# Seven PSUM banks for the scores of the last batch, and four early transposes between the stages of an attention and mixture-of-experts kernel

## The edit

From unit 5 of the last batch on, scores and side tasks rotate over seven banks: the four of the ring and the three of the maxima. Between the steps of the last output, TensorE also transposes chunks 0 to 3 of the next stage into ring banks 0 to 2; VectorE copies chunks 0, 2 and 3 and ScalarE chunk 1 into a tile that both blocks share. The second block starts its transposes with chunk 4.

```diff
+DEEP_UNIT = 5
+SOONER = 4
...
+    DEEP_FROM = len(RING) * (BATCH - 1) + exp_place[GROUP * DEEP_UNIT]
+    DEEP = [(DEEP_FROM + i) % RING_BANKS for i in range(RING_BANKS)] + list(range(RING_BANKS, RING_BANKS + BANKS))
+
+    def bank_no(n):
+
+        return n % RING_BANKS if n < DEEP_FROM else DEEP[(n - DEEP_FROM) % len(DEEP)]
...
         batches(body)
         pv(BATCH - 1, 1, UNITS - 1)
+        def sooner_T(k):
+
+            pe.wait_ge(first_normed, k + 1)
+            if k >= SPARE_BANK:
+                pe.wait_ge(sooner_rd, k - SPARE_BANK + 1)
+            for t in range(ST):
+                mm = nc.tensor.transpose(ring_ps[:, k % SPARE_BANK, t * P:(t + 1) * P], z[:, k * ST + t, 0:E], ident[:, :])
+            mm.then_inc(sooner_wr, 1)
+
         pe.wait_ge(misc_rd, end)
+        sooner_T(0)
         t_norm(BATCH - 1, 1, spare_bank)
+        sooner_T(1)
         pe.wait_ge(misc_rd, end + 1)
         t_outT(1, spare_bank)
+        sooner_T(2)
         pe.wait_ge(misc_rd, end + 2)
         t_proj(spare_bank)
+        sooner_T(3)
...
         e_raw(BATCH - 1, 1, end)
-
+        act.wait_ge(sooner_wr, 2)
+        nc.scalar.copy(x1T_sooner[:, 1, :], ring_ps[:, 1, :])
         e_outT(end + 1, spare_bank)
...
+        def keep_sooner(k):
+            dve.wait_ge(sooner_wr, k + 1)
+            nc.vector.tensor_copy(x1T_sooner[:, k, :], ring_ps[:, k % SPARE_BANK, :]).then_inc(sooner_rd, 1)
...
         batches(body)
+        keep_sooner(0)
         invert(end, spare_bank)
         normalise(BATCH - 1, 1, 1, spare_bank)
         first_norm(BATCH - 2)
+        keep_sooner(2)
+        keep_sooner(3)
...
-        for k in range(CHUNKS):
+        for k in range(SOONER, CHUNKS):
             chunk_T(k)
             g = (k - WAYS) // WAYS
             if g >= 0 and k % WAYS == 0:
                 router(g)
```

More of the change, by code:

```diff
@@ L37, with attention @@
 UNITS = NG * ST
+DEEP_UNIT = 5
+SOONER = 4
 EPS = 1e-5
 TWO_ONES = 1.0 + 0x3F80 / 2.0 ** 23
-def attention(nc, ctx, block, x_dram, wqkv_dram, wout_dram, xT_dram, ident, ident_dram, z, moments, rstd, attn_last, w_r, early_loads, choice_rows, zero):
+def attention(nc, ctx, block, x_dram, wqkv_dram, wout_dram, xT_dram, ident, ident_dram, z, moments, rstd, attn_last, w_r, early_loads, choice_rows, zero, x1T_sooner):
     def sb(name, shape, dt):
@@ L128, in attention @@
     rstd_done = sem("rstd_done")
+    first_normed = sem("first_normed")
+    sooner_wr = sem("sooner_wr")
+    sooner_rd = sem("sooner_rd")
     x_tok = x_dram.rearrange("b (t p) e -> b p t e", p=P)
@@ L164, in attention, with bank_at @@
     task_place = {i: p for p, (kind, i) in enumerate(RING) if kind == "misc"}
+    DEEP_FROM = len(RING) * (BATCH - 1) + exp_place[GROUP * DEEP_UNIT]
+    DEEP = [(DEEP_FROM + i) % RING_BANKS for i in range(RING_BANKS)] + list(range(RING_BANKS, RING_BANKS + BANKS))
+    def bank_no(n):
+        return n % RING_BANKS if n < DEEP_FROM else DEEP[(n - DEEP_FROM) % len(DEEP)]
+    def bank_at(b, place):
+        no = bank_no(len(RING) * b + place)
+        return ring_ps[:, no, :] if no < RING_BANKS else max_ps[:, no - RING_BANKS, :]
     def exp_bank(b, n):
-        return ring_ps[:, (len(RING) * b + exp_place[n]) % RING_BANKS, :]
+        return bank_at(b, exp_place[n])
     def task_bank(b, u):
-        return ring_ps[:, (len(RING) * b + task_place[u]) % RING_BANKS, :]
+        return bank_at(b, task_place[u])
+    spare_bank = ring_ps[:, SPARE_BANK, :]
     def first_bank(n):
         return ring_ps[:, (SPARE_BANK - n) % RING_BANKS, :]
-    spare_bank = ring_ps[:, SPARE_BANK, :]
     def last_in_bank(b, place):
[L179 to L183, removed]
+        n = len(RING) * b + place
+        for m in range(n - 1, max(n - 3 * len(DEEP), 0) - 1, -1):
+            of, (kind, i) = m // len(RING), RING[m % len(RING)]
+            if bank_no(m) == bank_no(n) and (kind == "exp" or has(TASK[i], of)):
                 return kind, of, i
-            place -= RING_BANKS
-        return None, 0, 0
+        return "max" if bank_no(n) >= RING_BANKS else None, 0, 0
     def before_bank(n):
@@ L400, in claim @@
                 pe.wait_ge(misc_rd, tasks_before(of, i) + 1)
+            elif kind == "max":
+                pe.wait_ge(max_done, TILES_B * BATCH)
             else:
@@ L750, in first_norm @@
             for t in range(b * ST, (b + 1) * ST):
-                nc.vector.tensor_scalar(z[:, t, 0:E], z[:, t, 0:E], moments[:, t, 0:1], rstd[:, t:t + 1], ALU.subtract, ALU.mult)
+                last = nc.vector.tensor_scalar(z[:, t, 0:E], z[:, t, 0:E], moments[:, t, 0:1], rstd[:, t:t + 1],
+                                               ALU.subtract, ALU.mult)
+            last.then_inc(first_normed, 1)
+        def keep_sooner(k):
+            dve.wait_ge(sooner_wr, k + 1)
+            nc.vector.tensor_copy(x1T_sooner[:, k, :], ring_ps[:, k % SPARE_BANK, :]).then_inc(sooner_rd, 1)
         def keep_moments(b):
@@ L876, with feed_forward @@
 NORM_TILES = ST // 2
-def feed_forward(nc, ctx, block, w, ident, z, moments, rstd, attn_last, w_r, fw1, fb1, sum_rows, out_dram):
+def feed_forward(nc, ctx, block, w, ident, z, moments, rstd, attn_last, w_r, fw1, fb1, sum_rows, out_dram, x1T_sooner):
     def sb(name, shape, dt=F32):
@@ L910, in feed_forward @@
     ones = sb("ones_bf", [P, P], BF16)
-    x1T = sb("x1T", [P, CHUNKS, S])
+    x1T_rest = sb("x1T_rest", [P, CHUNKS - SOONER, S])
     hidden = [sb(f"hidden{i}", [P, FC, S]) for i in range(2)]
@@ L1012, in tiles_of, with x1T @@
         return slice(k * ST, (k + 1) * ST)
+    def x1T(k):
+        return x1T_sooner[:, k, :] if k < SOONER else x1T_rest[:, k - SOONER, :]
     def loaded(k, c):
-        return x1T[:, 2 * (k % RING_LOADS) + c, :].rearrange("p (t e) -> p t e", t=ST)
+        return x1T(2 * (k % RING_LOADS) + c).rearrange("p (t e) -> p t e", t=ST)
     @block.sync
@@ L1102, in chunk_T @@
             pe.wait_ge(x1_ready, k + 1)
-            if k > 1:
-                pe.wait_ge(tr_rd, k - 1)
+            if k > SOONER + 1:
+                pe.wait_ge(tr_rd, k - SOONER - 1)
             for t in range(ST):
@@ L1109, in router @@
         def router(g):
-            pe.wait_ge(tr_rd, g * WAYS + WAYS)
+            if g * WAYS + WAYS > SOONER:
+                pe.wait_ge(tr_rd, g * WAYS + WAYS - SOONER)
             for j in range(WAYS):
-                mm = nc.tensor.matmul(logit_ps[VW * j:VW * (j + 1), :], w_r[:, :], x1T[:, g * WAYS + j, :],
+                mm = nc.tensor.matmul(logit_ps[VW * j:VW * (j + 1), :], w_r[:, :], x1T(g * WAYS + j),
                                       start=True, stop=True)
@@ L1142, in layer1 @@
                 pe.wait_ge(h_rd, FC * (place(k) - 1) + f + 1)
-            nc.tensor.matmul(h_ps[:, f, :], fw1[:, f * P:(f + 1) * P], x1T[:, k, :], start=True, stop=True).then_inc(h_wr, 1)
+            nc.tensor.matmul(h_ps[:, f, :], fw1[:, f * P:(f + 1) * P], x1T(k), start=True, stop=True).then_inc(h_wr, 1)
         def layer2(k, t):
@@ L1196, in rows_T @@
             if e >= 2:
-                pe.wait_ge(tr_rd, CHUNKS + e - 1)
+                pe.wait_ge(tr_rd, CHUNKS - SOONER + e - 1)
             for tile, first, n, at in pieces_of(e):
@@ L1221, in _ @@
                 rows_T(e + 1)
-            pe.wait_ge(tr_rd, CHUNKS + e + 1)
+            pe.wait_ge(tr_rd, CHUNKS - SOONER + e + 1)
             for f in range(FC):
@@ L1244, in keep_x1T @@
         def keep_x1T(k):
-            act.wait_ge(tr_wr, k + 1)
-            nc.scalar.copy(x1T[:, k, :], tr_x[k % 2][:, :]).then_inc(tr_rd, 1)
+            act.wait_ge(tr_wr, k - SOONER + 1)
+            nc.scalar.copy(x1T(k), tr_x[k % 2][:, :]).then_inc(tr_rd, 1)
         def keep_router(g):
@@ L1300, in keep_T @@
         def keep_T(e):
-            act.wait_ge(tr_wr, CHUNKS + e + 1)
+            act.wait_ge(tr_wr, CHUNKS - SOONER + e + 1)
             if e >= 2:
@@ L1544, in program @@
           nc.sbuf_tensor("ident", [P, P], F32) as ident, nc.sbuf_tensor("zero_row", [P, E], F32) as zero,
-          nc.sbuf_tensor("w_r", [P, VW], F32) as w_r,
+          nc.sbuf_tensor("w_r", [P, VW], F32) as w_r, nc.sbuf_tensor("x1T_sooner", [P, SOONER, S], F32) as x1T_sooner,
           nc.sbuf_tensor("fw1_sb", [P, FF], F32) as fw1, nc.sbuf_tensor("fb1_sb", [P, FC], F32) as fb1):
@@ L1551, in program @@
             attention(nc, ctx, block, x, w_qkv, w_out, w["xT"], ident, w["ident"], z, moments, rstd, attn_last, w_r,
-                      ((w_r[:, 0:EXP], w["Wr"]), (fw1[:, :], w["fw1"]), (fb1[:, :], w["fb1"])), choice_rows, zero)
+                      ((w_r[:, 0:EXP], w["Wr"]), (fw1[:, :], w["fw1"]), (fb1[:, :], w["fb1"])), choice_rows, zero, x1T_sooner)
             nc.disable_value_cache = False
@@ L1555, in program @@
             block = ctx.enter_context(nc.Block())
-            feed_forward(nc, ctx, block, w, ident, z, moments, rstd, attn_last, w_r, fw1, fb1, sum_rows, out)
+            feed_forward(nc, ctx, block, w, ident, z, moments, rstd, attn_last, w_r, fw1, fb1, sum_rows, out, x1T_sooner)
```

## What the kernel has to compute

```python
# attention
qkv = jnp.einsum('bse,ef->bsf', x, w_qkv)            # q, k, v: b, 16 heads, 512, 8
scores = jnp.einsum('bhsd,bhtd->bhst', q, k) * scale
attn = jax.nn.softmax(scores, axis=-1)
out = jnp.einsum('bhst,bhtd->bhsd', attn, v)
x = _layernorm(x + jnp.einsum('bse,ef->bsf', out, w_out))
# feed forward: top 2 of 8 experts, 320 places for each; tokens that overflow use the fallback y_fb
probs = jax.nn.softmax(xf @ Wr, axis=-1)
scores, experts = jax.lax.top_k(probs, TOP_K)
y_fb = jax.nn.gelu(xf @ fw1 + fb1, approximate=False) @ fw2 + fb2
for e in range(N_EXPERTS):
    ...
    h = jax.nn.gelu(xf[idx] @ W1[e] + b1[e], approximate=False)
    y_e = h @ W2[e] + b2[e]
    y = y.at[idx].add(y_e * (w_e[idx] * valid)[:, None])
x = _layernorm(x + y)
```

## The kernel as it stood

| what | value |
|---|---|
| time, median of 3 executions | 1009.9 us (1007.58 to 1010.37) |
| profiled execution, its own time | 1008.22 us |
| its span in the profile | 1006.2 us |
| TensorE, VectorE, ScalarE busy | 953.1, 871.3, 706.1 us |
| exponentials (L585), mean of one | 601 ns, x1024 |
| row maxima out of PSUM (L700), mean of one, 128x512 | 679 ns, x1024 |
| last batch's last exponential ends | about 798.8 us |
| second block's first instruction | 805.67 us |
| granted TensorE clock, mean | 0.971 of full speed |

### Profiler output for the unedited kernel

How to read it: one execution, slowest core, us unless ns; L and a number is a source line. 1 busy time by engine, 2 the same in 40 slices (tenths; PEclk the granted TensorE clock), 3 DMA queues, 4 the chain that set the end, 5 groups by cost and what they waited for, 6 DMA issues and landing times. The chain is left out here.

```text
span 1006.2 us, 18753 instructions
## 1 busy us (share of the span) xinstructions
PE 953.1 (95%) x6840; PEld 362.2 (36%) x6840; DVE 871.3 (87%) x1905; ACT 706.1 (70%) x1394; POOL 248.9 (25%) x272
## 2 busy tenths in 40 slices
PE   3969999999999999999999999999999889999993
PEld 1112323232333323332323333232322246678673
DVE  5969999999898999999999989999998479927697
ACT  2048878788787888787788878787878675344455
POOL 3002031322313030313122230303011000066376
PEclk8579999999999999999999999999999999999997
DMA  5743536355454635353545546353501070421475
GB/s 160 205 78 117 117 117 137 121 114 158 119 137 112 148 120 118 117 118 119 135 136 110 153 116 151 116 131 117 107 23 34 1 213 13 167 50 41 143 216 163
DMA packets 105084, 119.99 MB, mean 119 GB/s; under 512 B 14304, under 2 KB 85344, under 8 KB 104992
## 3 DMA queue, kind: packets, MB, share of 16 engines
q1 hardware_dynamic: 101008, 110.51, 40.9%
q0 software_dynamic: 2480, 6.64, 2.7%
q10 hardware_dynamic: 1504, 1.64, 0.5%
HBM read 61.86 MB, written 56.10 MB: 117 GB/s over the span
## 5 line engine op out<-in xcount | busy, mean ns | idle before, releaser
L700 DVE TENSOR_REDUCE neg_max<-max_ps 128x1 f32<-128x512 f32 x1024 | 650.1, 679 | 60.4 <-PE max_ps L455 54.1
L585 ACT ACTIVATE probs<-ring_ps 128x512 f32<-128x512 f32 x1024 | 540.4, 601 | 150.6 <-PE ring_ps L473 150.4
L455 PE MATMUL max_ps<-k_main,q_main 64*128 64x512 bf16 x1024 | 379.0, 393 | 12.3 <-DMA q_main<-qk_rows 11.0
L473 PE MATMUL ring_ps<-q_tail,k_tail 64*128 64x512 bf16 x1024 | 318.0, 378 | 9.1 <-DMA q_tail<-max_part 9.1
L463 PE MATMUL ring_ps<-q_main,k_main 64*128 64x512 bf16 x1024 | 308.7, 381 | 1.7 <-ACT probs L585 1.2
L484 PE MATMUL pv_ps<-probs,v_ones 128*32 128x512 f32 x2048 | 272.8, 605 | 0.8 <-ACT probs L585 0.8
L463 PEld LDWEIGHTS ring_ps<-q_main,k_main 64*128 64x128 bf16 x1024 | 70.0, 94 | 270.9 <-ACT probs L585 223.9
L455 PEld LDWEIGHTS max_ps<-k_main,q_main 64*128 64x128 bf16 x1024 | 95.8, 94 | 133.7 <-DVE neg_max L700 80.2
L473 PEld LDWEIGHTS ring_ps<-q_tail,k_tail 64*128 64x128 bf16 x1024 | 95.1, 95 | 25.3 <-DMA q_tail<-max_part 9.6
L365 POOL TENSOR_TENSOR z_stage<-z,attn_out 128x512 f32<-128x512 f32 x15 | 19.4, 1295 | 296.8 <-issue 274.4
L484 PEld LDWEIGHTS pv_ps<-probs,v_ones 128*32 128x32 f32 x2048 | 40.3, 108 | 79.5 <-ACT probs L585 49.0
(11 more groups left out here) (181 smaller groups left out, 814.0 us busy)
## 6 DMA issues: line engine op xcount, KB each, us to landing
qk_rows<-part SPq DMA_DIRECT2D x93, 384.0 KB, 3.3
q_main<-qk_rows SPq DMA_DIRECT2D x62, 256.0 KB
k_main<-qk_rows SPq DMA_DIRECT2D x62, 256.0 KB
sum_rows<-zero_row SPq DMA_DIRECT2D x16, 512.0 KB, 3.4
x1T<-sum_rows SPq DMA_DIRECT2D x32, 256.0 KB, 3.5
x_rows<-z SPq DMA_DIRECT2D x16, 272.0 KB, 3.4
z<-in_L_attn_x SPq DMA_DIRECT2D x16, 256.0 KB, 8.6
out<-y_fb SPq DMA_DIRECT2D x16, 256.0 KB, 2.5
```

Of the source, the lines that this page charges most:

```text
L455: nc.tensor.matmul(max_ps[:, n % BANKS, :], q_main[c][rows, pair, t * P:(t + 1) * P], k_main[c][rows, pair, :], start=True, stop=True).the ...
L473: nc.tensor.matmul(exp_bank(b, n), k_tail[c][rows_of(j % 2), 2 * g + j // 2, t * P:(t + 1) * P], q_tail[c][rows_of(j % 2), 2 * g + j // 2, ...
L585: nc.scalar.activation(probs[u % 2][:, j, :], exp_bank(b, n), ACT.Exp, scale=SCALE).then_inc(exp_done, 1)
L700: nc.vector.tensor_reduce(neg_max[pair // HP][:, parity_of(slot), pair % HP, t:t + 1], max_ps[:, n % BANKS, :], AX.X, ALU.max, negate=True ...
```

## On the chip

About level: a run takes 0.26% less time than it did.

The changed kernel took 1006.14 us (median of 11 executions, 1003.56 to 1008.47) against 1007.9 us for the kernel before beside it (11 executions, 1005.53 to 1011.16). The ratio is 0.9974, with a 95% interval of 0.9962 to 0.9986: faster by 0.26%, or 2.6 us. The ratio comes from all executions of both kernels and is not that of the two medians, which are 1.8 us apart; where this text says that a kernel took so many us less, it goes by the ratio. One execution of the kernel before in the later comparison, of 1088.53 us at a mean clock of 0.833, is left out of the ratios. The profiled execution took 1006.23 us, with a span of 1004.3 us.

A forecast was written before the change was run, and what follows sets the result against it. Once the maxima are gone, the prediction took ScalarE, with short gaps, to bound the last batch. Its terms, -3.7 + 0.7 - 0.1 = -3.1 us from 1009.9, gave 1006.8 us, range 1004.6 to 1009.2.

The forecast's parts named there:

- The banks: Last batch: seven banks let the next unit's scores start right behind pv, removing about 3.7 of ScalarE's 4.4 us of waits.
- The case in which pv holds the scores back: Last batch: pv, not the banks, delays scores; gaps stay, only the later meeting counts, 1010.6 us; no chance of its own.
- The later meeting of the engines: Between the blocks: VectorE's copy of the last early transpose ends near 806.15 us, so the blocks meet 0.7 us later.
- The second block's start: Routing work: logits of group 0 ready some 3 us sooner, but VectorE's norm of the last batch limits the gain to 0.1 us.
- TensorE's lead: Second block: TensorE gets ahead, then waits for VectorE at the ranks and one-hot products, whose places are fixed; no cost counted.

The follow-up runs named there:

- the later comparison: Banks alone, early transposes alone, changed kernel with its wait filled, and changed kernel again, on one chip beside 31 executions of the kernel before, median 1010.48 us.

## Review

### Why the prediction was right in its total and wrong in one step

The forecast was 1006.8 us, 3.1 us less than 1009.9 us; measured were 1006.14 us and, by the ratio to the kernel before beside it, 2.6 us less (1.4 to 3.8). The main cause of the gain is that the scores of the last batch rotate over seven PSUM banks in place of four: that change alone, without the early transposes, took 3.8 us off. One effect that was set to nothing, TensorE's longer wait in the second block, had a price of 1.6 to 2.9 us. (A batch is 16 units of four score tiles each. "The last batch's stretch" below runs from ScalarE's last copy of row maxima, in unit 4, to its copy of the last result out of PSUM.)

**The banks: right, sized a little too high.** I said that with four banks the next unit's last scores wait for this unit's exponentials, and that seven banks would take 3.7 of ScalarE's 4.4 us of waits. The last batch's stretch fell from 29.6 to 26.2 us in every trace with seven banks, five of five: 3.4 us. ScalarE's waits for scores in it fell from 4.4 to 1.4 us. With only the banks changed the ratio was 0.9962 (0.9951 to 0.9974), 3.8 us less than the kernel before. That is as much as the whole change gained in the same comparison (3.5 us), and it settles the main cause. The case in which pv holds the scores back, my way to a slower kernel, did not come: with seven banks the scores start right behind pv.

**The later meeting of the engines: right, 0.5 and not 0.7 us.** I said that the copy of the last early transpose would end last and let the two blocks meet later. The fourth early transpose can start only behind the output product, and VectorE's copy of it ends last. The four transposes flow into the product's end, though: they were done 0.44 us behind it, where I had added their full 0.66 us. The copy took 0.69 us, as taken from the row maxima.

**The second block's start: 0.4 and not 0.1 us.** I said that VectorE's layer norm of the last batch, and not the router's logits, would set the start of the routing work. It does: the work began as the norm ended. The routing work began 6.1 us into the block where it had taken 6.45. About 0.1 us of that is the wait for the logits, 0.2 us a shorter wait for the constants' load.

**TensorE's lead: this step was wrong.** With four chunks already transposed, I wrote, TensorE gets ahead and then waits for VectorE at the rank products (small products that number the tokens of each expert), and I gave that no price, since their places are fixed. The waiting is right: 3.7 us idle in place of 1.3. But the granted clock was 0.56 to 0.69 on average over the products behind it, at whose ends VectorE waits. The stretch from the first to the third rank product took 5.4 to 6.7 us in place of 3.8, which is 1.6 to 2.9 us on the chain. With three unused products in that wait, TensorE idled 1.2 us, the clock stayed at 1.00 and the stretch took 3.8 us: the idle time is the cause. In place of nothing, the lead cost 1.6 to 2.9 us.

**Why the total held all the same: in part by luck.** The forecast counted from 1009.9 us, where the kernel before took 1007.9 us beside the changed one, and the missed cost was met by a gain that nobody had forecast. By the stages, the changed kernel should have gained 3.4 - 0.5 + 0.4 = 3.3 us less 1.6 to 2.9, so 0.4 to 1.7 us. It gained 2.6 us in the first comparison (11 executions of each kernel) and 3.5 us in the second (0.9965, interval 0.9952 to 0.9978). Something gives back 0.9 to 3.1 us that the traces compared here don't hold; what it is stays open. A candidate is the clock between the blocks. Without early transposes it fell to 0.50 in one of four traces, at a price of 3.1 us, and in none of four with them; they fill the waits of the last output. That is too few to be shown, and neither of the two traces of the kernel before has such a fall. It would fit that the early transposes alone cost only 0.5 us by the times (ratio 1.0005, 0.9992 to 1.0018) where their stages add up to 1.7 us. So the early transposes bring nothing that can be measured, and the banks alone are as fast as the whole change (0.9962 and 0.9965 side by side).

### What to carry to other kernels

When one consumer of PSUM banks ends before the others, hand its banks on: here a ring one unit deep made ScalarE's and TensorE's beats wait for each other, though each alone would fit, and ScalarE's short repeated waits for TensorE in the profile showed it. Before moving work off an engine that will then wait, look at how long it will stand idle and what runs right behind the wait: here 2.4 us more of idle TensorE cost 1.6 to 2.9 us on the chain. And compare stages between fixed events before naming a cause for 2 us, for single executions of one kernel differ by more than that.

### What the runs showed of the hardware that was not expected

- TensorE idle for 3.71 to 3.75 us was followed by granted clocks of 0.56 to 0.69 over the next 5.5 to 7.0 us (three traces of three). Idle for 1.2 to 1.3 us it kept 1.00 (five of five).
- The clock also fell once without one long wait. In one trace of the kernel with only the banks changed, TensorE was busy for 1.88 and 1.49 us of two stretches of 3 us at the end of attention, and the clock went to 0.50; in the other trace of the same kernel it stayed at 1.00. The Trainium skill, on the page "TensorE: Matmul & The Clock Gate", section "Part 1: The HAM clock gate", says that the number of slow matmuls with which one kernel begins varies from run to run. The 1.6 and 2.9 us that the changed kernel lost behind its wait in two traces vary likewise.
- The two profiled executions of before and after were already 2.1 us apart at ScalarE's last copy of row maxima, in unit 4 of the last batch (770.40 and 768.34), where the two kernels still do the same work. A difference of 2.2 us is there at 86 us, where TensorE's wait for a load was 9.1 us in the one and 6.9 in the other. It doesn't belong to the change: in the second trace of the changed kernel the same copy came at 771.00, and in that of the kernel before at 769.54.
